# Shared stage of a gated cross-attention and expert kernel: rows read earlier, experts chosen one batch ahead, seven experts' weights preloaded

**Profiler page.** How to read it: one execution, slowest core, us unless ns; L and a number is a source line. 1 busy time by engine, 2 the same in 40 slices (tenths; PEclk the granted TensorE clock), 3 DMA queues, 4 the chain that set the end, 5 groups by cost and what they waited for, 6 DMA issues and landing times. The chain is left out here.

```text
span 3251.4 us, 42577 instructions
## 1 busy us (share of the span) xinstructions
PE 2811.8 (86%) x14876; PEld 1192.9 (37%) x14876; DVE 1727.0 (53%) x2854; ACT 1387.3 (43%) x2460; POOL 1806.8 (56%) x1570
## 2 busy tenths in 40 slices
PE   5898988899889888988899898889888689996986
PEld 3223333333333333333333333333332344443765
DVE  6566556656565656566556655665653324342222
ACT  3155445644564455455545544564456211010111
POOL 0285566556655665657566656755669223324555
PEclk9799999899999999999999999999999789998999
DMA  4111012110211031103112101211011221222997
GB/s 127 33 44 52 21 34 70 52 35 20 78 48 44 11 97 39 34 21 92 29 34 69 52 21 34 69 52 34 21 51 29 79 89 66 78 78 73 271 279 194
DMA packets 146578, 215.53 MB, mean 66 GB/s; under 512 B 24984, under 2 KB 78232, under 8 KB 146368
## 3 DMA queue, kind: packets, MB, share of 16 engines
q1 hardware_dynamic: 130496, 195.95, 20.0%
q0 software_dynamic: 15872, 16.87, 2.8%
HBM read 126.49 MB, written 34.24 MB: 49 GB/s over the span
## 5 line engine op out<-in xcount | busy, mean ns | idle before, releaser
L1510 POOL TENSOR_TENSOR prob_acc<-prob_acc,probs 128x512 f32<-128x512 f32 x1152 | 1430.1, 1275 | 484.7 <-ACT probs L1038 484.2
L1038 ACT ACTIVATE probs<-s_ps 128x512 f32<-128x512 f32 (+1 forms) x1664 | 939.0, 596 | 806.8 <-PE s_ps L810 787.3
L1253 DVE TENSOR_REDUCE piece_max<-r_all 128x2 f32<-128x802 f32 (+1 forms) x1024 | 965.2, 986 | 229.1 <-PE r_all L732 223.6
L810 PE MATMUL s_ps<-q_stack,k_flat 97*128 97x512 f16 (+1 forms) x1664 | 630.0, 397 | 73.9 <-ACT probs L1038 66.0
L732 PE MATMUL r_all<-k_flat,q_stack 96*128 96x401 f16 (+1 forms) x2048 | 552.3, 353 | 131.7 <-DVE piece_max L1253 80.2
L824 PE MATMUL o_ps<-probs,v_sb 128*32 128x512 f32 (+1 forms) x3328 | 462.8, 629 | 21.4 <-ACT probs L1038 21.4
L810 PEld LDWEIGHTS s_ps<-q_stack,k_flat 97*128 97x128 f16 (+1 forms) x1664 | 161.5, 102 | 635.6 <-ACT probs L1038 411.5
L1507 POOL COPY prob_acc<-probs 128x512 f32<-128x512 f32 x128 | 72.8, 612 | 507.2 <-PE sum_ps L844 372.2
L732 PEld LDWEIGHTS r_all<-k_flat,q_stack 96*128 96x128 f16 x2048 | 178.3, 100 | 392.7 <-DVE piece_max L1253 143.1
L1542 POOL DMA_INDIRECT slot_rows<-payload,slot x128 | 125.3, 979 | 317.7 <-DVE slot L1440 194.7
L1246 DVE SCALAR_TENSOR_TENSOR k_lo<-r_all,bk_col,k_hi 128x400 f16<-128x400 f32 (+1 forms) x128 | 81.8, 639 | 280.7 <-ACT k_hi L996 280.7
(11 more groups left out here) (193 smaller groups left out, 2752.8 us busy)
## 6 DMA issues: line engine op xcount, KB each, us to landing
k_flat<-k_hi SPq DMA_DIRECT2D x256, 100.1 KB, 2.2
ctx_raw<-in_ctx SPq DMA_DIRECT2D x96, 256.0 KB, 2.9
v_sb<-in_L_ffn_w SPq DMA_DIRECT2D x48, 512.0 KB
xin<-in_x SPq DMA_DIRECT2D x16, 1024.0 KB, 5.6
k_flat<-k_lo SPq DMA_DIRECT2D x128, 100.1 KB, 2.2
ctx_hi<-in_L_ffn_w SPq DMA_DIRECT2D x24, 512.0 KB
ctx_lo<-in_L_ffn_w SPq DMA_DIRECT2D x24, 512.0 KB
q_stack<-q_hi SPq DMA_DIRECT2D x256, 32.0 KB, 1.8
```

The costliest lines, as they stand in the source:

```text
L810: nc.tensor.matmul(s_ps[j % SBANKS][0:w, :], k_stack[:, g % 2, j, kt * P:kt * P + w], q_stack[:, g % 2, j, :], start=True, stop=True).then ...
L1038: nc.scalar.activation(probs[0:w, slot, j, :], s_ps[j % SBANKS][0:w, :], ACT.Exp).then_inc(probs_ready, 1)
L1253: V.reduce_max(piece_max[:, j * TT + qt, 2 * i:2 * i + 2], r_all[:, k:k + 2, 0:MAX_WIDE[i]], X_AXIS).then_inc(free_of(*key), 1)
L1510: last = G.tensor_tensor(prob_acc[:, j, :], prob_acc[:, j, :], probs[:, slot, j, :], ALU.add)
```

**Starting point.**

| | before |
|---|---|
| median of 3 executions | 3242.39 us (3241.46 to 3244.53) |
| the profiled execution, its time | 3254.07 us |
| the profiled execution, its span | 3251.4 us |
| granted TensorE clock over the span | 0.95 |
| PE busy | 2811.8 us (86%) |
| DVE busy | 1727.0 us (53%) |
| ACT busy | 1387.3 us (43%) |
| POOL busy | 1806.8 us (56%) |
| PE busy, 2700 to 2750 us (shared stage) | 47.64 us of 50 |
| PE busy, 3050 to 3100 us (expert stage) | 42.70 us of 50 |
| GB/s moved in the same two stretches | 64 and 292 |

**Task.**

```python
def reference(x, ctx, ...):          # x: 8 x 512 x 512, float32
    x = x + tanh(g_xattn) * cross_attention(layernorm(x), ctx)      # 16 heads, 1601 keys
    h = layernorm(x).reshape(4096, 512)
    scores = sigmoid(h @ gate_w.T)                                   # 32 experts
    # 2 best of 4 groups of experts, then the 4 best experts of a token
    topk_idx, topk_w = choose(scores + gate_bias, scores)
    pos = (cumsum(onehot(topk_idx)) * onehot).sum(-1) - 1            # place in the expert's list
    slot = where(pos < 128, pos, dropped)                            # 128 places an expert
    out = sum over a token's experts of topk_w * (silu(g @ w1) * (g @ w3)) @ w2
    shared = (silu(h @ shared_gate) * (h @ shared_up)) @ shared_down # 512 x 512 each
    return x + tanh(g_ffn) * (out + shared)
```

**Modification.**

- SyncE reads the first batch's rows and the shared gate's weights during the last attention group, and the second batch's rows (h_in of batch 1) ahead of the store of the last batch's rows. The first batch's rows have another place (in ctx_lo).
- The transposes and the logits of batch f + 1 stand ahead of the down tiles of batch f; cum and total stand after the first four gate and up tiles.
- VectorE chooses the experts of batch f + 1 in four parts, one ahead of each addition of a down tile of batch f, and computes their slots after the second SwiGLU tile of f + 1. The experts of batch 0 are chosen ahead of its first SwiGLU tile.
- The experts' weights have nine homes in place of four, pieced together from blocks of buffers that the shared stage doesn't use. Seven experts are loaded during the shared stage, two after its last store.
- The slots are read back ahead of the last batch's store, and the first gathers wait for the last batch's SwiGLU in place of its stores.

```diff
--- before.py
+++ after.py
@@ -57,6 +57,7 @@
 FIRST_X = 1
 UN = 4
 AHEAD = UN - 1
+HOMES, EARLY_HOMES, FREE_HOMES = 9, 7, 5
 HALF = D // 2
 DMA = 16
 
@@ -155,13 +156,13 @@
 
 def ffn_tiles(f):
 
-    order = gate_tiles(f)
+    gates = gate_tiles(f)
+    order = gates[0:4] + [("cum", f), ("total", f)] + gates[4:]
     if f == 0:
         order += [("oiT", B - 1, c) for c in range(DC)] + [("y", B - 1, t) for t in range(TT)]
-    order += [("cum", f), ("total", f)]
-    order += [("hT", f + 1, c) for c in range(DC)] if f + 1 < B else []
-    order += [("down", f, t) for t in range(TT)]
-    return order + ([("logits", f + 1)] if f + 1 < B else [])
+    if f + 1 < B:
+        order += [("hT", f + 1, c) for c in range(DC)] + [("logits", f + 1)]
+    return order + [("down", f, t) for t in range(TT)]
@@ -310,7 +311,8 @@
         k_lo = sb("k_lo", [P, M], FP16)
         k_flat = sb("k_flat", [P, 2 * GH * M], FP16)
         k_stack = k_flat[0:KSPLIT + 1, :].rearrange("p (r j m) -> p r j m", r=2, j=GH)
-        q_stack = sb("q_stack", [KSPLIT + 1, 2, GH, N], FP16)
+        q_stack_full = sb("q_stack", [P, 2, GH, N], FP16)
+        q_stack = q_stack_full[0:KSPLIT + 1, :, :, :]
         piece_max = sb("piece_max", [P, GH * TT, PIECES], FP32)
         row_max = sb("row_max", [P, GH * TT], FP32)
@@ -325,7 +327,7 @@
         hT, actT = probs[:, 0], probs[:, 1]
         sg, su, sd = (k_flat[:, i * 2 * DC * FS:(i + 1) * 2 * DC * FS].bitcast(FP32).rearrange("p (c n) -> p c n", c=DC)
                       for i in range(3))
-        h_in = (prob_acc[:, :, :], probs[:, 2])
+        h_in = (ctx_lo_flat[:, 0:2 * TT * D].bitcast(FP32).rearrange("p (t d) -> p t d", t=TT), probs[:, 2])
         x1_in = (v_sb[:, 0:TT, :], v_sb[:, TT:2 * TT, :])
         sig, gsil = oT_sb, sum_sb
 
@@ -362,11 +364,27 @@
             return buf[:, first:first + count, :].rearrange(pattern, **sizes)
 
         w_len = DC * F
-        homes = [c[:, 0:6 * w_len].bitcast(FP32) for c in (ctx_hi_flat, ctx_lo_flat)]
-        homes += [v_sb[:, i * 6:i * 6 + 6, :].rearrange("p a n -> p (a n)") for i in range(2)]
-        e_w1 = [h[:, 0:w_len].rearrange("p (c f) -> p c f", c=DC) for h in homes]
-        e_w3 = [h[:, w_len:2 * w_len].rearrange("p (c f) -> p c f", c=DC) for h in homes]
-        e_w2 = [h[:, 2 * w_len:3 * w_len].rearrange("p (f d) -> p f d", f=FC) for h in homes]
+
+        def blocks_of(flat, numbers):
+            return [flat[:, i * 2 * w_len:(i + 1) * 2 * w_len].bitcast(FP32) for i in numbers]
+
+        free_blocks = blocks_of(ctx_hi_flat, range(3)) + blocks_of(ctx_lo_flat, [2])
+        for split in (wkv_hi, wkv_lo):
+            free_blocks += blocks_of(split[:, :, :, :].rearrange("p w c n -> p (w c n)"), range(2))
+        free_blocks += blocks_of(q_stack_full[:, :, :, :].rearrange("p r j n -> p (r j n)"), range(2))
+        for turned in (wqT, qT_int):
+            free_blocks += blocks_of(turned[:, :, :].rearrange("p c n -> p (c n)"), [0])
+        free_blocks += [prob_acc[:, 2 * i:2 * i + 2, :].rearrange("p j n -> p (j n)") for i in range(2)]
+        free_blocks += [ctx_raw[:, 0:2, :].rearrange("p s n -> p (s n)")]
+        late_blocks = [rows_[:, 2 * i:2 * i + 2, :].rearrange("p t n -> p (t n)") for rows_ in (xin, work) for i in range(2)]
+        for turned in (wpT, oT_int):
+            late_blocks += blocks_of(turned[:, :, :].rearrange("p c n -> p (c n)"), [0])
+        v_blocks = [v_sb[:, 2 * i:2 * i + 2, :].rearrange("p a n -> p (a n)") for i in range(6)]
+        homes = free_blocks + late_blocks + v_blocks
...
@@ -435,8 +453,8 @@
         h_ready = sem("h_ready")
         h_out = sem("h_out")
         x1_out = sem("x1_out")
-        h_back = sem("h_back")
-        x1_back = sem("x1_back")
+        h_back = [sem(f"h_back{i}") for i in range(2)]
+        x1_back = [sem(f"x1_back{i}") for i in range(2)]
         scores_read = sem("scores_read")
         sig_ready = sem("sig_ready")
...
@@ -578,49 +596,67 @@
                     if nb < B:
                         maxima_turned(nb, ng)
 
-            def ffn_in(f):
+            def h_in_of(f):
 
                 if f >= 2:
                     key = ("hT", f - 2, DC - 1)
                     sp.wait_ge(bank_full[ring.last_bank(*key)], ring.done(*key))
+                sp.wait_ge(h_out, (f + 1) * DMA)
+                sp.dma_start(h_in[f % 2], h_v[f]).then_inc(h_back[f % 2], DMA)
+
+            def x1_in_of(f):
+
+                if f >= 2:
                     sp.wait_ge(out_written, (f - 1) * DMA)
-                sp.wait_ge(h_out, (f + 1) * DMA)
                 sp.wait_ge(x1_out, (f + 1) * DMA)
-                sp.dma_start(h_in[f % 2], h_v[f]).then_inc(h_back, DMA)
-                sp.dma_start(x1_in[f % 2], x1_v[f]).then_inc(x1_back, DMA)
+                sp.dma_start(x1_in[f % 2], x1_v[f]).then_inc(x1_back[f % 2], DMA)
+
+            def shared_weights_in(wt, src):
+                sp.dma_start(wt[:, :, :], src.rearrange("(c p) n -> p c n", p=P)).then_inc(shared_in, DMA)
 
             sp.wait_ge(x_quantised, B * TT)
             sp.dma_start(xin[:, :, :], x_v[B - 1]).then_inc(x_again, DMA)
+            key = ("k", B - 1, GROUPS - 1, PIECES - 1)
+            sp.wait_ge(bank_full[ring.last_bank(*key)], ring.done(*key))
+            h_in_of(0)
+            sp.wait_ge(probs_ready, step_of(B - 1, GROUPS - 1, 0) * GH)
+            shared_weights_in(sg, shared_gate)
             sp.wait_ge(acc_summed, B * GROUPS)
-            ffn_in(0)
-            for wt, src in ((sg, shared_gate), (su, shared_up), (sd, shared_down)):
-                sp.dma_start(wt[:, :, :], src.rearrange("(c p) n -> p c n", p=P)).then_inc(shared_in, DMA)
+            shared_weights_in(su, shared_up)
+            h_in_of(1)
+            shared_weights_in(sd, shared_down)
+            for f in range(2):
+                x1_in_of(f)
             rows_out(B - 1)
 
             def expert_weights_in(e):
 
-                u = e % UN
+                u = e % HOMES
                 sp.dma_start(e_w1[u], w1_v[e]).then_inc(e_w_in[u], DMA)
                 sp.dma_start(e_w3[u], w3_v[e]).then_inc(e_w_in[u], DMA)
                 sp.dma_start(e_w2[u], w2_v[e]).then_inc(e_w_in[u], DMA)
 
             for f in range(B):
-                if f + 1 < B:
-                    ffn_in(f + 1)
-                if f == B - 2:
-                    expert_weights_in(0)
-                    expert_weights_in(1)
+                if 2 <= f + 1 < B:
+                    h_in_of(f + 1)
+                    x1_in_of(f + 1)
+                if f == 1:
+                    sp.wait_ge(h_out, B * DMA)
+                    sp.wait_ge(x1_out, B * DMA)
+                if 1 <= f <= EARLY_HOMES:
+                    expert_weights_in(f - 1)
+                if f == B - 1:
+                    sp.wait_ge(slots_written, B * TT * TOPK * DMA)
+                    sp.dma_start(e_slots[:, :, :], slot_v).then_inc(e_slots_in, DMA)
                 sp.wait_ge(out_ready, f + 1)
                 sp.dma_start(out_v[f], x1_in[f % 2]).then_inc(out_written, DMA)
             sp.wait_ge(out_written, B * DMA)
             sp.wait_ge(route_ready, B)
-            expert_weights_in(2)
-            expert_weights_in(3)
@@ -760,7 +796,7 @@
                                                 start=(c == 0), stop=(c == DC - 1))
                 elif kind == "hT":
                     c = key[2]
-                    pe.wait_ge(h_back, (b + 1) * DMA)
+                    pe.wait_ge(h_back[b % 2], (b // 2 + 1) * DMA)
                     ps = open_tile(*key)
                     for t in range(TT):
...
@@ -885,8 +921,8 @@
 
             rows_transposed(0)
             for e in range(E):
-                u = e % UN
-                pe.wait_ge(e_w_in[u], (e // UN + 1) * 3 * DMA)
+                u = e % HOMES
+                pe.wait_ge(e_w_in[u], (e // HOMES + 1) * 3 * DMA)
 
                 wait_read(pe, "hgT", e)
...
                 V.scalar_tensor_tensor(out=x1[:, t, :], in0=ps[:, :], scalar=tanhs[:, 1:2], in1=x1[:, t, :],
                                        op0=ALU.mult, op1=ALU.add).then_inc(free_of("down", f, t), 1)
 
-            for f in range(B):
-                for c, part in enumerate((scores_in_groups, best_groups_and_experts, expert_masks, expert_weights)):
-                    swiglu(c)
-                    part()
-                if f == 0:
-                    for t in range(TT):
-                        tile(("y", B - 1, t))
-                    for at in (H_STATS, H_RSTD):
-                        h_part(B - 1, at)
+            def slots_of_experts(f):
 
                 ps = full(dve, "cum", f)
                 V.tensor_tensor(cum[:, :, :], ps[:, 0:TT * E].rearrange("p (t e) -> p t e", t=TT),
@@ -1420,16 +1448,13 @@
                 wait_read(dve, "cum", f)
                 ps = full(dve, "total", f)
                 V.tensor_tensor(carry[:, :], ps[:, 0:E], carry[:, :], ALU.add).then_inc(free_of("total", f), 1)
-                dve.wait_ge(x1_back, (f + 1) * DMA)
 
```

(66 more changed lines are left out.)

**Estimate beforehand.** It took the shared network as TensorE's own work, the experts as tied to serial gathers and scatter-adds with transfers near their limit. Gains of 11, 5, 19 and 22 us sum to 57 us: 3185 us, range 3163 to 3208 us.

**After the run.** New time over old: 0.9883, so faster.

| | before | after |
|---|---|---|
| median | 3243.46 us (3241.46 to 3246.44, 4 runs) | 3207.75 us (3197.74 to 3209.67, 4 runs) |
| ratio after / before | | 0.9883, 95% interval 0.9861 to 0.9905 |
| span of the profiled execution | 3251.4 us | 3205.2 us |
| granted TensorE clock over the span | 0.95 | 0.953 |
| expert stage, from its first transposes to the end | 245.5 us | 237.1 us |

The two profiled executions differ by 46 us, the medians by 36. Some 11 us of this lie ahead of the change: the profiled execution of before ran 11 us over its median, and its attention ended that much later. The last matmuls of the attention's sums show it, in the timelines of PE (start, duration, what); the first row is of before, the second of after.

What follows compares the result with a forecast made beforehand.

Steps and rivals of the forecast that it cites:

- the sum's four terms: Gains of 11 us (first gap), 5 us (between batches), 19 us (last gap) and 22 us (expert stage), together 57 us.
- The first gap: Start of the shared stage: reading the second batch's rows ahead removes the 20.4 us wait down to ScalarE's normalisation, 11 us gained.
- The last gap: Before the first gather, 25.3 us: slot writes start earlier, gathers run under the down products, 6 us stay, 19 us gained.
- The steady batches: Between shared batches: the 10.5 us of waits for cum go, copies of the next rows are no longer hidden, 5 us gained.
- The expert stage: The 32 experts, 245 us: five more loaded ahead save 7.9 MB, 28 us at 279 GB/s, limited by gather waits; 22 us counted.
- The feared rival: Expert stage: weights nine experts ahead crowd adds and gathers, 8.8 us an expert, stage 35 us longer, 3255 us; slower 0.03.

**Why the prediction was right in its direction and too large in its sum.**

**The main cause of the measured gain.** The kernel went from 3243.46 to 3207.75 us because two gaps of TensorE closed, one at each end of the shared stage. They brought 10.4 and 18.3 of the 34.7 us that the traces show behind the attention. The prediction had 3185 us with 3163 to 3208 us: the direction was right, and the time came out 0.25 us inside the range's upper edge. Executions of the changed kernel lie between 3197.74 and 3209.67 us, so on which side of that edge their median falls is luck. Two of the sum's four terms held, the other two were some 21 us too large together.

**The first gap: right.** The prediction counted 11 us for reading the second batch's rows ahead of the last store, and argued that ScalarE's last normalisation would then set the end of the gap. It was 10.4 us, and the copies of the transposes do follow that normalisation directly (2578.35 + 2.92 = 2581.27 us, then 2581.28 us). With the read of these rows put back behind the store, and nothing else, the kernel took 3222.21 us, and the logits behind the gap came 13.5 us later.

**The last gap: right in the main.** The prediction counted 19 us, because the 16 slot writes start earlier and the gathers then run under the down products, with 6 us of the wait for the first gather left over; 18.3 us were gained, and 7.0 us of the 25.3 are left. The earlier slot writes are shown. With the last batch's slots computed after its fourth SwiGLU again, that wait was 19.8 us and the kernel took 3219.14 us. But the gathers did not get under the down products: the first was issued 1.9 us after the last product had ended, and the 7.0 us left are the end of the slots' chain and the gather itself. That the estimate of 6 us left over came out so near is in part luck.

**The steady batches: the wrong sign.** The prediction took the wait for cum (10.5 us in all) away and charged something for the copies of the transposes, which the down products no longer hide: 5 us gained. TensorE did idle less from the second batch's gates to the last batch's, 6.1 us in place of 12.9, but these batches took 2.4 us longer. The step that failed is that it counted the waits alone and put the clock behind them at nothing. Before, the granted clock fell behind the waits for cum, for some 3.5 us in most batches; now it falls to 0.50 behind the wait of 1.0 us and the narrow logits, for some 7 us. By the estimate from stretches of 1 us the lowered clock cost 11.5 us of these six batches before and 22.2 us after, more than the shorter waits gave. With one down tile between the transposes and the logits, which hides the copies, the clock cost 5.1 us, a batch took 47.8 us in place of 51.9 and the kernel 3183.55 us. That is 4.0 us a batch, of which 1.0 us is the wait and some 3 us the clock. The Trainium skill ("TensorE: Matmul & The Clock Gate", Part 1) says that the clock is gated by how busy the engine has lately been; the rows agree in part, with 0.50 for 6 us behind the wait of 1.03 us, and 1.00 throughout in half of the batches without it. In the other half it fell although the trace shows TensorE busy throughout, so idle time in the trace does not decide it alone; what else does stays open.

**The expert stage: the mis-sized term.** The prediction counted 22 us, leaning on 7.9 MB less to load at 279 GB/s (28 us), and took the transfers to be near their limit. The stage gained 8.3 us. The loads were not what it waited for: PE's waits name no expert's weights, neither before nor after, and with two experts preloaded instead of seven the stage was only 6.4 us longer while 345 GB/s were moved. PE waits there for gathers in the main: past the first one these waits came to 23.0 us before (the 14.6 us that the prediction read, and 8.4 us in two rows for gathers into other buffers, which it left out) and 13.5 us after. What sets the pace is the chain of scatter-adds, each waiting for the one of the expert before it. Their landing takes 6.2 us where weights are loaded beside them, 6.9 us with two experts preloaded and the loads at 345 GB/s, and 3.8 us where no weights are loaded. VectorE waited 138.8 us for them before and 98.7 us in the changed kernel, and GpSimd issues the gathers behind them, so those come late too. Two runs show it from both sides: without the loads of experts 9 to 31 (3191.52 us in all), and without the adds but with all loads (3169.07 us), an expert took 6.14 us, TensorE's own pace (48.80 us busy of 50), against 6.85 us in the changed kernel and 7.08 us before (from the first to the last w2 product, divided by 31). Five preloaded experts are five experts without a load beside them, and 5 times 0.9 us, the difference between 7.0 us an expert among the loads and 6.1 us in the tail, is 5 us, near the 6.4 us measured; the change's other parts are left with some 2 of the 8.3 us.

The Trainium skill ("DMA: Bandwidth & Descriptors", Queues, rings and completion order) says that each DMA engine takes turns between the queues that have work for it, a whole packet at a time; that the adds, in a queue of their own, land in 6.2 us beside the loads and in 3.8 us without agrees with it. Whether it is these turns or the writes themselves that stretch a landing was not taken apart.

**The feared rival.** The prediction's way to a slower kernel, loads that crowd the adds until an expert takes 8.8 us, named the right mechanism: loads do slow the adds. But VectorE waited for the adds before the change as well, and longer (138.8 us), and seven preloads take loads out of the stage instead of adding any. Its 3255 us do not follow from its terms: 35 us more in the stage give 3242 us with the 35 us of earlier gains kept and 3277 us without them.

**What to carry to other kernels.**

Before bytes are taken off a stage, read which wait ends last in it: here the transfers ran near 290 GB/s, and yet no engine waited for the weights, but for a serial chain of small adds that the weights made slow. Count a short wait of TensorE with the clock behind it: 1.0 us of waiting beside narrow tiles cost some 4 us a batch, and one wide tile put in between gave them back on average. A wait that is taken away counts with its clock too, and so does the one that takes its place. Gaps at the seams of a stage are the safer estimate: two of them, priced from the chain of waits, came out within 1 us, though for one of them not all of the reasoning held.

**What the runs showed of the hardware that was not expected.**

- The granted clock's fall behind the same wait is not certain. Six of these kernels, the changed one and all edits but that of the down tile, wait 0.9 to 1.04 us for the copies in each of their batches three to seven; of these 30 batches four had no fall and two a shorter one (1.7 us lost in place of 3.4 or more). With the second batch's rows read late, one batch of six had no such stretch behind a wait of 1.04 us, and the next a shorter one behind 0.88 us. Logits to logits, the first took 48.3 us instead of 51.6 us, and its four down products took 13.81 us, where those of a batch with the fall took 16.35 us in the changed kernel:

```profile
2804.74 3.73 PE r_all L809 x32
2808.47 13.81 PE r_all L833 x32
```

- Executions of one kernel differ by up to 26 us, and the granted clock over the span differs with them: with two experts preloaded, 0.951 in the one of 3223.13 us and 0.960 in the one of 3196.69 us. In the changed kernel's trace such falls cost some 22 us in six batches; which stretches differed between executions is not shown. A difference under 10 us is better read from the stretch it acts on than from the total.
- A half add of 128 rows of 1 KB keeps GpSimd for 1.55 us to issue, in every kernel here that has adds, and lands after 3.6 us at the least.
